# Two rounds of the middle stages, one beside the other's experts, through a single PSUM bank

### What does this kernel compute?

```python
x = L0_attn_x
x = x + _layernorm(_L0_attn_ref(_layernorm(x), Wq, Wk, Wv, Wo))            # causal attention
x = x + _layernorm(_L0_ffn_ref(_layernorm(x), ...))                        # mixture of experts
x = x + _layernorm(_L1_attn_ref(_layernorm(x), W_qkv, b_qkv, W_out, b_out))  # attention, no mask
x = x + _layernorm(_L1_ffn_ref(_layernorm(x), ...))                        # three quantised low-rank blocks

def _L0_ffn_ref(x, ...):
    router_logits = sigmoid(x @ gate_w + gate_b)                 # 16 experts
    expert_values, expert_indices = top_k(router_logits, k=2)
    expert_values = expert_values / sum(expert_values, axis=-1, keepdims=True)
    hg = einsum('bsd,edi->bsei', x, experts_wg)                  # inner width 64
    hu = einsum('bsd,edi->bsei', x, experts_wu)
    all_outputs = einsum('bsei,eid->bsed', silu(hg) * hu, experts_wd)
    selected = take_along_axis(all_outputs, expert_indices[..., None], axis=2)
    return x + _mlp(x, shared_wg, shared_wu, shared_wd) + sum(expert_values[..., None] * selected, axis=2)
```

### Which lines change?

The second round's way in is issued in pieces between the units of the first round's experts, and the first round's way out between the units of the second round's. Each engine has a generator that yields the number of the unit after which its next piece is issued; `Beside.reach(n)` issues what is due. Every product of these pieces goes through bank 7, one chunk at a time, and ScalarE copies it out (to `yl` or `xT`) before the next one. The second round gets its own transposed input (`flat[0]`) and its own output (`flat[1]`); where POOL and DVE each added half of a branch to x, POOL adds all of it for the two overlapped pieces. The second round's way out stays as it was. The stores of the first round's parts are behind its split as before, in the same queue.

```diff
+class Beside:
+    def __init__(self, work):
+        self.work = work
+        self.unit = next(work)
+    def reach(self, n):
+        while self.unit is not None and self.unit <= n:
+            self.unit = next(self.work, None)
...
+        xTs = [xT, flat[0]]
+        yT = [qk[:, 0, :], flat[1]]
...
 # POOL
+            add_all(pool, pj1.norm, a_added, 1)
+            add_all(pool, nE, m_sum, 0)
+            third_parts(pool, spB, 0)
+            add_branch(pool, nE, m_added, 1)
+            third_parts(pool, spB, 1)
...
 # ACT
+            def one_bank_copy(act, dst, turned, n, out):
+                act.wait_ge(turned.handle, turned.at(0, n))
+                act.activation(dst, bank[7], ACT.Copy).then_inc(out.handle, 1)
+            def enter_second(act):
+                for u in range(CH):
+                    yield u + 2
+                    one_bank_copy(act, flat_yl[:, cols(u)], pj1.done, CH + u + 1, a_out)
+                for u in range(CH):
+                    yield 12 + u
+                    norm_chunk(act, pj1.norm, 1, u, yl_tile, yl_tile)
+                for u in range(CH + 1):
+                    yield 21 + u
+                    if u < CH:
+                        norm_chunk(act, nM, 1, u, lambda j: xr(1, j), xn_tile)
+                    if u:
+                        one_bank_copy(act, xTs[1][:, cols(u - 1)], tM.turned, CH + u, tM.ready)
+                yield 28
+                act.wait_ge(g_biased.handle, g_biased.at(1, 1))
+                act.activation(sg[:], wgt[:], ACT.Sigmoid).then_inc(g_sig.handle, 1)
...
+                beside = Beside(work(act))
                 for n in range(1, NU):
+                    beside.reach(n)
                     silu(n)
...
 # DVE: moments() and weights() are the old norm statistics and router code, cut by yields
+            def enter_second(dve):
+                for u in range(CH):
+                    yield u
+                    if u == 0:
+                        dve.wait_ge(pj1.loaded.handle, pj1.loaded.at(1, 2 * CH * 16))
+                    dve.tensor_tensor(pj1.ctxn[1][:, cols(u)], pj1.ctxb[1][:, cols(u)], pj1.denb[1][:, cols(u)], ALU.mult)\
+                        .then_inc(pj1.ctx.handle, 1)
+                yield 4
+                for i, _ in enumerate(moments(dve, pj1.norm, 1, yl_tile, ...)):
+                    yield 5 + i
+                yield 13
+                for i, _ in enumerate(moments(dve, nM, 1, lambda j: xr(1, j), ...)):
+                    yield 14 + i
+                yield 26
+                for i, _ in enumerate(weights(dve, 1)):
+                    yield 28 + i
+            def leave_first(dve):
+                yield 1
+                for i, _ in enumerate(moments(dve, nE, 0, yl_tile, ...)):
+                    yield 2 + i
+                yield 10
+                for i, _ in enumerate(moments(dve, nS, 0, lambda j: xr(0, j), ...)):
+                    yield 11 + i
+                for u in range(CH):
+                    yield 24 + 3 * u
+                    biased_values(dve, 0, u)
+                    yield 25 + 3 * u
+                    for _ in split_chunk(dve, spB, 0, s_first, u):
+                        yield 26 + 3 * u
...
 # PE
+            def enter_second():
+                for u in range(CH):
+                    yield u + 1
+                    pe.wait_ge(a_out.handle, a_out.at(0, u))
+                    project_out(pj1, 1, W_O, [u], bank[7])
+                for u in range(CH):
+                    yield 21 + u
+                    pe.wait_ge(a_out.handle, a_out.at(0, CH))
+                    pe.wait_ge(tM.ready.handle, tM.ready.at(1, u))
+                    turn_chunk(nM, tM, 1, u, bank[7])
+                yield 25
+                logits(1, bank[7])
+            def leave_first():
+                for u in range(CH):
+                    yield u
...
+                    turn_back(0, u, bank[7])
+                for u in range(CH):
+                    yield 18 + u
...
+                    turn_chunk(nS, tS, 0, u, bank[7])
+                for u in range(CH):
+                    yield 22 + 3 * u
...
+                    pe.matmul(bank[7], WT[:, W_Q1, :], xT[:, cols(u)], start=True, stop=True).then_inc(s_one.handle, 1)
+                    yield 23 + 3 * u
+                    pe.wait_ge(s_q_read.handle, s_q_read.at(0, u + 1))
+                    pe.matmul(bank[7], WT[:, W_K1, :], xT[:, cols(u)], start=True, stop=True).then_inc(s_one.handle, 1)
+                    yield 24 + 3 * u
+                    pe.wait_ge(s_first.handle, s_first.at(0, u + 1))
+                    values(u, bank[7]).then_inc(s_one.handle, 1)
...
                 for n in range(1, NU):
                     expert_up(n)
                     expert_down(n - 1)
+                    beside.reach(n)
```

More of the change, by code:

```diff
@@ L292, in stack_kernel, with __init__ @@
         class Project:
-            def __init__(s, name, shuffled, later, bias):
+            def __init__(s, name, shuffled, later, later_n, bias):
                 s.shuffled, s.bias = shuffled, bias
                 s.ctxb, s.denb = ([sp, l] for sp, l in zip((spare[:, 0:CH * CW], spare[:, CH * CW:2 * CH * CW]), later))
-                s.ctxn = [spare[:, 2 * CH * CW:3 * CH * CW], flat[2]]
+                s.ctxn = [spare[:, 2 * CH * CW:3 * CH * CW], later_n]
                 s.biased = signal(f"{name}_biased", CH)
@@ L303, in __init__ @@
                 s.added = Residual(f"{name}_add")
-        pj1 = Project("pj1", False, (flat[0], flat[1]), None)
+        pj1 = Project("pj1", False, (flat[0], flat[1]), spare[:, 0:CH * CW], None)
+        a_out = signal("a_out")
+        a_added = signal("a_added")
         nM, tM = Norm("nM"), Turn("tM")
@@ L325, in stack_kernel @@
         m_added = Residual("m_add")
+        m_out = signal("m_out")
+        m_sum = signal("m_sum")
         nS, tS = Norm("nS"), Turn("tS")
-        s_proj = signal("s_proj", CH)
+        s_proj = signal("s_proj")
+        s_one = signal("s_one")
+        s_q_read = signal("s_q_read")
         s_first = signal("s_first", CH, 1)
@@ L615, in _, with add_all @@
             stage_values(pool, at1, a_evac, pj1)
[L616 to L620, removed]
+            def add_all(pool, nm, added, it):
+                for u in range(CH):
+                    s = nm.done[u // 2]
+                    pool.wait_ge(s.handle, s.at(it, u % 2 * 4 + 4))
+                    pool.tensor_tensor(xr(it, 4 * u, 4), xr(it, 4 * u, 4), yl[:, 4 * u:4 * u + 4, :], ALU.add)\
+                        .then_inc(added.handle, 1)
+            add_all(pool, pj1.norm, a_added, 1)
[3 more added lines that the diff above has]
+            third_parts(pool, spB, 1)
             stage_values(pool, at2, s_v, pj2)
@@ L651, in norm, with norm_chunk @@
                         .then_inc(nm.done[1].handle, 1)
+            def norm_chunk(act, nm, it, u, src, dst):
+                if u == 0:
+                    act.wait_ge(nm.chain.handle, nm.chain.at(it + 1, 0))
+                    act.activation(bears_act[:], eps_col[:], ACT.Copy)
+                for j in range(4 * u, 4 * u + 4):
+                    act.activation(dst(j), src(j), ACT.Identity, scale=rstd[:, j:j + 1], bias=nmr[:, j:j + 1])\
+                        .then_inc(nm.done[u // 2].handle, 1)
             def turn_copy(act, tn, it):
@@ new lines, in queries_keys, with leave_first @@
+            def queries_keys(act, it, u, side, src, last):
+                s, b = ((SCALE, bq_scaled[:]), (1.0, bqkv[:, 1:2]))[side]
+                act.activation(qk[:, side, cols(u)], src, ACT.Identity, scale=s, bias=b)
+                ins = act.activation(parts[:, 0, side, cols(u)], src, ACT.Identity, scale=s, bias=b)
+                if last is not None:
+                    ins.then_inc(last.handle, 1)
+            def leave_first(act):
+                for u in range(CH):
+                    yield u + 1
+                    one_bank_copy(act, flat_yl[:, cols(u)], m_back, u + 1, m_out)
+                for u in range(CH):
+                    yield 9 + u
+                    norm_chunk(act, nE, 0, u, yl_tile, yl_tile)
+                for u in range(CH + 1):
+                    yield 18 + u
+                    if u < CH:
+                        norm_chunk(act, nS, 0, u, lambda j: xr(0, j), xn_tile)
+                    if u:
+                        one_bank_copy(act, xT[:, cols(u - 1)], tS.turned, u, tS.ready)
+                for u in range(CH):
+                    for side in range(2):
+                        yield 23 + 3 * u + side
+                        act.wait_ge(s_one.handle, s_one.at(0, 3 * u + side + 1))
+                        queries_keys(act, 0, u, side, bank[7], (s_q_read, s_first)[side])
@@ L748, in silu @@
+            turn_copy(act, tM, 0)
+            act.wait_ge(g_biased.handle, g_biased.at(0, 1))
+            act.activation(sg[:], wgt[:], ACT.Sigmoid).then_inc(g_sig.handle, 1)
+            for it, work in enumerate((enter_second, leave_first)):
                 def silu(n):
```

(177 more changed lines are left out.)

21 lines of the change are left out of this document (6 added, 15 removed).

### Where does the old version spend its time?

One profiled execution on the slowest core, in us unless ns is written; L12 is line 12 of the kernel. 1 busy time (PEld: TensorE's weight loads), 2 busy tenths in 40 slices (PEclk: granted clock), 3 DMA queues, 4 the chain that ended last, 5 costly groups with the idle time before them and its releaser, 6 DMA issues. The chain is left out here.

```text
span 1747.5 us, 37187 instructions
## 1 busy us (share of the span) xinstructions
PE 1463.5 (84%) x14368; PEld 604.4 (35%) x14376; DVE 1371.8 (79%) x2117; ACT 1135.5 (65%) x2294; POOL 313.0 (18%) x672
## 2 busy tenths in 40 slices
PE   3479999999999798449955799999999999998555
PEld 2235555555554343324431122222222222233322
DVE  3758888888887445754468899999999999976876
ACT  3418888888887221431231499999999999986253
POOL 4312222222222000200002021211211211220000
PEclk9759999999999899669976699999999999999778
DMA  4341111111120100130004010110111111101000
GB/s 96 105 112 35 36 37 39 41 40 42 55 60 9 52 0 1 27 67 16 0 1 64 15 30 25 31 28 24 34 26 27 38 37 42 40 6 52 25 0 24
DMA packets 103317, 62.91 MB, mean 36 GB/s; under 512 B 73409, under 2 KB 79633, under 8 KB 103153
## 3 DMA queue, kind: packets, MB, share of 16 engines
q1 hardware_dynamic: 91760, 52.73, 12.0%
q0 software_dynamic: 9808, 6.66, 1.9%
q10 hardware_dynamic: 1584, 1.26, 0.3%
HBM read 39.84 MB, written 19.92 MB: 34 GB/s over the span
## 5 line engine op out<-in xcount | busy, mean ns | idle before, releaser
L931 DVE TENSOR_REDUCE negm<-wide 128x1 f32<-128x1024 f32 (+3 forms) x896 | 942.0, 1103 | 108.2 <-PE wide L1121 80.5
L681 ACT ACTIVATE Pr<-bank 128x512 f32<-128x512 f32 (+3 forms) x1792 | 893.5, 552 | 116.5 <-PE bank L1121 53.5
L1195 PE MATMUL bank<-Pr,Vop 128*32 128x256 f32 (+1 forms) x6912 | 546.1, 376 | 27.1 <-ACT cst L689 26.3
L1141 PE MATMUL wide<-Kop,Qop 48*128 48x512 bf16 (+3 forms) x1792 | 526.9, 374 | 46.5 <-DVE negm L931 39.2
L1173 PE MATMUL bank<-Qop,Kop 51*128 51x512 bf16 (+3 forms) x1984 | 535.2, 342 | 13.2 <-issue 6.9
L1173 PEld LDWEIGHTS bank<-Qop,Kop 51*128 51x128 bf16 x1984 | 138.8, 93 | 334.2 <-ACT Pr L681 256.4
L1195 PEld LDWEIGHTS bank<-Pr,Vop 128*32 128x32 f32 x6912 | 142.2, 108 | 262.3 <-ACT Pr L681 122.7
L572 POOL DMA_DIRECT2D ctxT<-cst x256 | 139.6, 559 | 155.3 <-ACT cst L689 153.7
L1141 PEld LDWEIGHTS wide<-Kop,Qop 48*128 48x128 bf16 x1792 | 118.7, 94 | 91.6 <-DVE negm L931 65.6
L542 POOL TENSOR_TENSOR mp<-negm,nought 128x16 bf16<-128x16 f32 x64 | 13.8, 216 | 722.4 <-DVE negm L931 722.4
L1121 PE MATMUL wide<-corner,corner_eye 64*128 64x64 bf16 x1024 | 110.0, 193 | 0.0
(11 more groups left out here) (217 smaller groups left out, 1405.3 us busy)
## 6 DMA issues: line engine op xcount, KB each, us to landing
ctxT<-cst POOLq DMA_DIRECT2D x256, 18.0 KB, 2.0
scr_0q<-parts SPq DMA_DIRECT2D x4, 768.0 KB, 3.9
scr_0k<-parts SPq DMA_DIRECT2D x4, 768.0 KB, 5.3
Qop<-scr_0q SPq DMA_DIRECT2D x64, 48.0 KB
Kop<-scr_0k SPq DMA_DIRECT2D x64, 48.0 KB
parts<-ctxT SPq DMA_DIRECT2D x12, 256.0 KB, 3.3
parts<-rden SPq DMA_DIRECT2D x12, 256.0 KB, 3.5
scr_1q<-parts SPq DMA_DIRECT2D x64, 48.0 KB, 2.3
```

The costliest lines, as they stand in the source:

```text
L681: act.activation(by_head(Pr[kt % 4])[:, a, c:c + n], at.bank[e][:, 0:n], ACT.Exp)\
L931: dve.tensor_reduce(negm[u % 2][:, heads[0]:heads[-1] + 1, qt], src, AX.X, ALU.max, negate=True)\
L1141: last = pe.matmul(w[:, 0:m], Qop[u][rows, tok(qt)], Kop[u][rows, c:c + m], start=True, stop=not diag)
L1195: last = pe.matmul(pv[32 * k:32 * k + 32, lo * P:hi * P], Vop[u][:, kt, a, :], by_head(Pr[kt % 4])[:, a, c:c + (hi - lo) * P], start=kt == ...
```

### How fast was the old version?

| what | value |
|---|---|
| median of 3 runs | 1757.35 us (1754.3 to 1760.56) |
| the profiled execution: its time, its span | 1749.28 us, 1747.5 us |
| mean granted TensorE clock | 0.918 of full |
| busy, share of the span | PE 84%, DVE 79%, ACT 65%, POOL 18% |
| first round's experts | about 585 to 690 us of the span |
| second round's experts | about 781 to 888 us |

### What was predicted before the run?

TensorE was taken to bound the expert stage, with an exposed chain across engines between the two stages; -85 - 4 + 26 + 18 + 4 = -41 gave 1716 us, 8 times in 10 between 1696 and 1741.

### What happened to the run time?

Change in run time: -3.6%.

The changed kernel takes 1696.36 us, median of 4 runs (1694.6 to 1699.85), against 1758.95 us for the kernel before (1754.3 to 1766.06, 4 runs, with three of the runs told above among them): 62.6 us less, a ratio of 0.9643 with a 95% interval of 0.9606 to 0.968. The profiled execution after has a span of 1694.9 us and a mean granted clock of 0.928. The two profiled spans differ by only 52.6 us, because the profiled execution before, at 1749.28 us, was faster than every timed run of that kernel (lowest 1754.07).

A forecast was written before the change was run, and what follows sets the result against it.

The forecast's parts named there:

- the removal of the chains: Between the two expert stages: 91 us of chain across engines goes, except about 6 for the second round's unit 0: -85.
- TensorE's own work: The inserted pieces' TensorE time, 25 us over 700:780, now lengthens a full TensorE: +26 with the tail before 700.
- The clock: Second experts start without the low clock; their matmul pair at 781.46 took twice its full-clock time: -4 us.
- The stalls: Beside the experts, insertions longer than DVE's 1.4 us free per unit hold the two-unit pipeline; with other waits, +18 us.
- the 2.2 us of the split's subtraction: On DVE beside the experts: each split subtraction takes 2.2 us, counted within the +18 us for insertions and waits.
- The strongest way to the other side: Some 50 pieces waiting through bank 7 each hold an expert unit 1.5 us; clock falls: 1770 us; slower overall 0.04.
- The stores: First round's DRAM stores and second attention's first loads start later, sharing the queue with second round's stores: +4 us.

### Why was the prediction right, and where its sum was not?

**The main cause.** The two rounds' dependency chains left TensorE at 38.6 busy us in an 89.0 us gap between two stages in which it was the full engine. Putting both chains beside those stages left a gap of 4.5 us. That is -84.5 us, of which 22.8 came back in longer expert stages and 1.1 more were gained in the stretch behind them: -62.8 over these stretches of the trace, -62.6 in the medians (1758.95 to 1696.36 us). I had put the removal of the chains at 85. With the way out alone issued in one go between the two expert stages, still through the single bank, the kernel took 1750.59 us, and with the way in alone so issued 1738.35 us, so each half has to lie beside the experts. The direction and the range, 1696 to 1741 us, held; the central 1716 was 20 us too slow, and the result lies at the very edge of the range.

**TensorE's own work: right.** I had sized the pieces at 26 us by busy time and granted clock. They hold 27.6 us of TensorE in the two expert stages. Issuing all of them twice made the kernel 26.2 us longer (1722.6 us), which shows that this is a price paid one for one.

**The clock: right in size, in part by luck.** I had counted 4 us for the second experts no longer starting at half clock. The two stages, less the pieces and the idle time, are 3.5 us shorter than before. That is a net number: the second stage, whose granted clock rose from 0.96 to 1.00, is 5.9 us shorter, and the first, where it fell from 0.98 to 0.96, is 2.4 us longer. That fall I had not foreseen; the last section looks at it.

**The stalls: this term failed.** I had added 18 us for insertions on DVE longer than its free time, about 1.4 us per unit of the experts. TensorE's idle time in the two stages fell instead, from 4.2 to 2.9 us. The premise holds and its application did not. The kernel after gives DVE one piece of at most 1.5 us per unit, but for two of the router's weights, as its timeline shows for the first norm (expert products at L1190 and L1192, statistics at L923):

```profile
614.11 0.69 DVE L1192 TENSOR_TENSOR Pr<-Pr,wide 128x512 f32<-128x512 f32 x1
614.72 0.87 DVE L923 BATCH_NORM_STATS2 st<-yl 128x6 f32<-128x128 f32 x4
616.18 0.69 DVE L1190 TENSOR_TENSOR Pr<-Pr,wide 128x512 f32<-128x512 f32 x1 [0.60 <-ACT Pr L837]
```

After each of these pieces DVE still waits 0.60 us for ACT. The two longer pieces, 2.75 and 2.0 us of the router's weights (695.86 to 698.61 and 699.97 to 701.95), do reach TensorE, for 0.66 and 0.17 us:

```profile
699.36 0.69 DVE L1192 TENSOR_TENSOR Pr<-Pr,wide 128x512 f32<-128x512 f32 x1
700.10 1.13 PE L1538 MATMUL bank<-Pr,wd 128*128 128x512 f32 x2 [0.66 <-DVE Pr L1192]
```

With the norm statistics in four blocks of 6.7 us instead of pieces, the kernel took 1723.74 us, 27.4 more: four stalls of 4.3 to 5.1 us where there had been none, and a lower clock after them. I had taken the 2.2 us of the split's subtraction for its own length as well, and it is 1.22 us; the last section says why. The strongest way to the other side had been that each of some 50 pieces holds an expert unit for 1.5 us; it falls with this term, since all pieces together made TensorE wait 0.8 us.

The Trainium skill, PSUM — Partial Sum Buffer, section "Engine vs sequencer instructions", says that the queues of ScalarE, VectorE and GpSimdE are strict FIFO. The trace agrees: in the uncut version the expert product at 627.14 us runs behind the whole 6.7 us block.

**The stores: this term failed too, by 4 us.** I had expected the later stores of the first round's parts to delay the second attention. They do make the queue later: the issue of the second round's last store ends 3.8 us ahead of the attention's first turned maxima (913.14 and 916.97 us), where it was 12.9 us ahead before (965.29 and 978.17 us). But the end of the second experts to those maxima took 88.9 us against 90.0, since the first two pairs' maxima on DVE and TensorE still end last, and from there to the final feed-forward stage the profiles show 606.2 us against 605.0.

The Trainium skill, Perfetto Trace Analysis, section "Optimization Strategy", says that a kernel whose most-contended engine changes over time may gain from interleaving those regimes. The trace agrees: TensorE is busy 101.82 of 103.90 us in the first experts and DVE, with 65.62 of 89.00 us, is the busiest engine between the two expert stages, and laying one beside the other gained 62.6 us.

### What carries over to other kernels?

Where a stage that keeps one engine full stands next to a chain that leaves all engines waiting, put the chain into the stage: it costs the chain's own time on the full engine, here 27.6 us for 84.5, and nothing for the other engines as long as each piece is about as short as that engine's free time per unit. Here DVE pieces of up to 1.5 us cost no wait, one of 2.75 us cost 0.66, and blocks of 6.7 us 4.3 to 5.1 each. Cut the pieces to that size, by operations and not by stages; the norm statistics in such blocks gave back 27.4 us. A resource that would be a slow serial chain when exposed (one PSUM bank, 9.7 us per chunk at half clock against 3.0 with six banks at full clock) is enough for the pieces, because a whole unit passes between two uses of it.

### What did the runs show of the hardware?

**DVE and GpSimd take turns on the split.** The same subtraction, two SBUF inputs of 128x1024 f32, takes 1.22 us in each of its four pieces beside the experts of the kernel after, and 1.23, 2.32 and twice 2.64 us in the same way out of the kernel before, whose timeline shows the reason:

```profile
721.19 1.23 DVE L914 TENSOR_TENSOR qk<-qk,parts 128x1024 f32<-128x1024 f32 x1 [1.83 <-ACT parts L771]
...
727.25 2.12 POOL L526 TENSOR_TENSOR parts<-qk,parts 128x1024 bf16<-128x1024 f32 x1 [1.89 <-DVE parts L915]
727.81 2.64 DVE L914 TENSOR_TENSOR qk<-qk,parts 128x1024 f32<-128x1024 f32 x1
```

The one at 727.81 ends at 730.45, which is 1.08 us after POOL's operation ends at 729.37: it did next to nothing while POOL ran. (The one of 2.32 us, too, ends 1.09 us after POOL's.) The Trainium skill, SBUF — State Buffer, section "SBUF: two separate sides", calls the port pair that the two engines share an exclusive lock, held for the whole instruction, also for a DVE operation with two SBUF inputs against a GpSimd operation that reads SBUF; the trace agrees. With the pieces a unit apart the two no longer meet. In the second round's way out, which the change left in one go, the same kernel after shows up to 2.77 us for it again.

**The clock fell while TensorE was busy throughout.** In the kernel after, 32 router matmuls of 16 columns run for 3.64 us without a gap, and the expert matmuls behind them slow down for some 4 us, which is a granted clock of 1.00 over the narrow matmuls (669.2 to 672.9), 0.62 behind them (672.9 to 677.4) and 0.91 over 660:680:

```profile
669.24 3.64 PE L1449 MATMUL bank<-gate_w,Pr 128*128 128x16 f32 x32
672.73 1.11 PE L1524 MATMUL bank<-xT,wg 128*128 128x512 f32 x2
673.67 1.88 PE L1524 MATMUL bank<-xT,wu 128*128 128x512 f32 x2
```

Two other runs bear on the cause. With every TensorE piece issued twice, 64 router matmuls take 9.14 us where twice 3.64 would be 7.28: the granted clock is 0.77 already over them, with TensorE busy throughout.

```profile
674.18 9.14 PE L1453 MATMUL bank<-gate_w,Pr 128*128 128x16 f32 x64
```

With no pieces beside the first experts at all, the granted clock is 1.00 from 600 to 692 us. So the fall comes with the pieces, and the doubled run puts it at the router's narrow matmuls: the other doubled pieces ahead of them, transposes among them, ran at full clock. No run changed the narrow matmuls alone, so that they are the cause is not fully shown.
